# The 32x32 squares of a graph layer's output moved from SBUF to SBUF in sixteen transfers, with the row statistics one chunk later and the normalisation apart from them

## What was changed

Before, four transfers wrote a block's squares into a DRAM array, `pre_norm`, and a fifth read it back as `row_in`, four chunks later in SP's order. Now sixteen transfers of 32 KB go from `squares` straight to `row_in`, four behind each of the chunk loads 7, 8, 9 and 10 (chunks are counted from 0). DVE computes the statistics behind its chunk 11 (before: behind chunk 10, together with the normalisation), and normalises behind chunk 12; ACT normalises its half behind chunk 14 (before 12). The normalised rows are stored in the next block's loop, at its chunk 4, and the waits for free buffers stand where the buffers are written. The first pass through the loop of layer 2 is unrolled for SP, ACT and DVE. `squares` is laid out by tiles of 128 nodes.

```diff
-    SPREAD_AT = 8
-    GATHER_AT = 12
-    NORM_READY_AT = 10
-    NORM_AT = 12
-    OUT_AT = CHUNKS - 1
+    SPREAD_AT = 7
+    STATS_AT = 11
+    SHIFT_AT = 12
+    NORM_AT = 14
+    OUT_AT = 4
...
-        squares = sb("squares", [P, HALVES, BLOCK])
+        squares = sb("squares", [P, TILES, HALVES, P])
...
-            def spread_squares(b):
-
-
-                sp.wait_ge(squares_ready, HALVES * (b + 1))
-                for i in range(P // QUAD):
-                    at = pre_norm[b].rearrange("(g r) (f i c) -> i r f g c", r=QUAD, f=HALVES, c=QUAD)
-                    sp.dma_start(at[i],
-                                 squares[i * QUAD:(i + 1) * QUAD].rearrange("r f (g c) -> r f g c", c=QUAD)
-                                 ).then_inc(spread_stored, 16)
-
-            def gather_rows(b):
-                sp.wait_ge(spread_stored, 16 * (P // QUAD) * (b + 1))
-                sp.dma_start(row_in[:], pre_norm[b].rearrange("(t p) d -> p t d", p=P)
-                             ).then_inc(row_landed, 16)
+            def spread_squares(b, i):
+
+
+                if i == 0:
+                    sp.wait_ge(squares_ready, HALVES * (b + 1))
+                    if not isinstance(b, int):
+                        sp.wait_ge(norm_ready[0], b)
+                        sp.wait_ge(norm_ready[1], b)
+                groups = P // QUAD
+                for q in range(groups):
+                    at = row_in[q * QUAD:(q + 1) * QUAD].rearrange("r t (f i c) -> r t f i c",
+                                                                   f=HALVES, c=QUAD)
+                    squared = squares[i * QUAD:(i + 1) * QUAD, :, :, q * QUAD:(q + 1) * QUAD]
+                    sp.dma_start(at[:, :, :, i, :], squared).then_inc(row_landed, 16)
...
-                    if c == SPREAD_AT and layer == 1 and not first:
-                        spread_squares(b - 1)
-                    if c == GATHER_AT and layer == 1 and not first:
-                        gather_rows(b - 1)
-                    if c == OUT_AT and layer == 1 and not first:
-                        store_rows(b - 1)
+                    if c in range(SPREAD_AT, SPREAD_AT + P // QUAD) and layer == 1 and not first:
+                        spread_squares(b - 1, c - SPREAD_AT)
+                    if c == OUT_AT and layer == 1 and not first and not isinstance(b, int):
+                        store_rows(b - 2)
...
-            with sp.Fori(1, BLOCKS) as b:
+            load_block(1, 1)
+            with sp.Fori(2, BLOCKS) as b:
                 load_block(1, b)
+            store_rows(LAST - 1)
...
             def normalize(b):
+                if not isinstance(b, int):
+                    act.wait_ge(out_stored[1], 16 * b)
                 act.wait_ge(shift_ready, b + 1)
...
-                if layer == 1 and not first:
-                    act.wait_ge(out_stored[1], 16 * b)
...
-            def normalize(b):
-                dve.wait_ge(row_landed, 16 * (b + 1))
+            def statistics(b):
+                dve.wait_ge(row_landed, 16 * MOVES * (b + 1))
...
+
+            def normalize(b):
                 dve.wait_ge(rstd_ready, b + 1)
...
+                if not isinstance(b, int):
+                    dve.wait_ge(out_stored[0], 16 * b)
                 for j in range(PAIR):
...
-                    if layer == 1 and not first and c == NORM_READY_AT:
+                    if layer == 1 and not first and c == STATS_AT:
+                        statistics(b - 1)
+                    if layer == 1 and not first and c == SHIFT_AT:
                         normalize(b - 1)
...
-                if layer == 1 and not first:
-                    dve.wait_ge(spread_stored, 16 * (P // QUAD) * b)
-                    dve.wait_ge(out_stored[0], 16 * b)
```

More of the change, by code:

```diff
@@ L14, with graph_resnorm_kernel @@
 EPS = 1e-5
-def graph_resnorm_kernel(nc, adj_t, x_t, x_rows, w1, w2, b1, b2, ident, h_t, pre_norm, out):
+def graph_resnorm_kernel(nc, adj_t, x_t, x_rows, w1, w2, b1, b2, ident, h_t, out):
     BLOCKS, CHUNKS = adj_t.shape[:2]
@@ L38, in graph_resnorm_kernel @@
     QUAD = 32
+    MOVES = (P // QUAD) ** 2
     TURN_AT = 1
-    SPREAD_AT = 8
-    GATHER_AT = 12
-    NORM_READY_AT = 10
-    NORM_AT = 12
-    OUT_AT = CHUNKS - 1
+    SPREAD_AT = 7
[3 more added lines that the diff above has]
+    OUT_AT = 4
     SELF_AT = 11
@@ L154, in graph_resnorm_kernel @@
         squares_ready = sem("squares_ready")
-        spread_stored = sem("spread_stored")
         row_landed = sem("row_landed")
@@ L448, in _ @@
             split_block(1, 0, first=True)
-            with act.Fori(1, BLOCKS) as b:
+            split_block(1, 1)
+            with act.Fori(2, BLOCKS) as b:
                 split_block(1, b)
-            act.wait_ge(out_stored[0], 16 * LAST)
+            for pair in range(2):
+                act.wait_ge(out_stored[pair], 16 * LAST)
             act.wait_ge(shift_ready, LAST + 1)
@@ L541, in turn_squares @@
                     dve.wait_ge(resid_ready, HALVES * b + half + 1)
-                    nc.vector.transpose(squares[:, half, :],
-                                        act_t[:, half, :]).then_inc(squares_ready, 1)
+                    nc.vector.transpose(squares[:, :, half, :], act_t[:, half, :].rearrange(
+                        "p (t n) -> p t n", n=P)).then_inc(squares_ready, 1)
             def residual_piece(piece, half):
@@ L656, in _ @@
             split_block(1, 0, first=True)
-            with dve.Fori(1, BLOCKS) as b:
+            split_block(1, 1)
+            with dve.Fori(2, BLOCKS) as b:
                 split_block(1, b)
@@ L678, in _ @@
                                         op=ALU.pow).then_inc(rstd_ready, 1)
+            pool.wait_ge(norm_ready[1], LAST)
             for piece in range(2):
@@ L885 @@
     h_t = nc.dram_tensor("h_t", arrays["x_t"].shape, F32).ap()
-    pre_norm = nc.dram_tensor("pre_norm", (blocks - 1, BLOCK, d), F32).ap()
     out = nc.dram_tensor("out", (blocks, 2, P, BLOCK // P // 2, d), F32, kind="ExternalOutput").ap()
-    graph_resnorm_kernel(nc, h_t=h_t, pre_norm=pre_norm, out=out, **ins)
+    graph_resnorm_kernel(nc, h_t=h_t, out=out, **ins)
     got = run_bass_kernel_spmd(nc, [arrays], core_ids=[0]).results[0]["out"]
```

## The program it belongs to

```python
def _graph_conv(feats, adj, W, b):
    agg = adj @ feats
    cat = jnp.concatenate([feats, agg], axis=-1)
    return jax.nn.relu(jnp.einsum('nd,df->nf', cat, W) + b)
h = _graph_conv(x, adj, W1, b1)
out = jax.nn.relu(_graph_conv(h, adj, W2, b2) + h)
x = _layernorm(x + out, axis=-1)      # eps 1e-5, no scale or shift
```

## The kernel as it stood

| | before |
|---|---|
| time, median of 3 | 804.77 us (804.16 to 805.07) |
| the profiled execution's own time | 803.54 us |
| its span in the profile | 801.7 us |
| PE busy | 792.4 us (99%) |
| DVE busy | 425.7 us (53%) |
| ACT busy | 343.6 us (43%) |
| POOL busy | 8.8 us (1%) |
| all traffic | 172.29 MB, mean 215 GB/s |
| granted TensorE clock | 0.998 of full speed |

### One profiled run, no edit

One profiled execution on the slowest core, in us unless ns is written; L12 is line 12 of the kernel. 1 busy time (PEld: TensorE's weight loads), 2 busy tenths in 40 slices (PEclk: granted clock), 3 DMA queues, 4 the chain that ended last, 5 costly groups with the idle time before them and its releaser, 6 DMA issues.

```text
span 801.7 us, 10358 instructions
## 1 busy us (share of the span) xinstructions
PE 792.4 (99%) x3591; PEld 658.3 (82%) x3591; DVE 425.7 (53%) x487; ACT 343.6 (43%) x365; POOL 8.8 (1%) x14
## 2 busy tenths in 40 slices
PE   9999999999999999999999999999999999999997
PEld 7888888888888888888888888887888888887876
DVE  6854444444454354544544556546565654656563
ACT  6744444444444444444435334343443434333441
POOL 0000000000000000000000000000000000000000
PEclk9999999999999999999999999999999999999999
DMA  9964655546546464464655667696876768687661
GB/s 334 390 234 160 214 176 176 195 157 209 184 156 211 157 209 157 168 224 159 207 171 211 208 169 260 253 287 235 257 262 181 260 248 284 235 262 258 180 248 47
DMA packets 82513, 172.29 MB, mean 215 GB/s; under 512 B 35008, under 2 KB 40256, under 8 KB 82496
## 3 DMA queue, kind: packets, MB, share of 16 engines
q1 hardware_dynamic: 81920, 171.53, 62.7%
q10 hardware_dynamic: 576, 0.52, 0.2%
HBM read 159.98 MB, written 12.06 MB: 215 GB/s over the span
## 4 chain that ended last, share of the span: by engine, by line
issue 97%; PE 2%; DVE 1%; POOL 0%; POOLq 0%; ACT 0%; DVEq 0%
PE acc L690 1%; PE acc L692 1%; PE acc L691 1%; POOL rstd L677 0%; DVE feat_lo L463 0%; DVE chunk_lo L463 0%; POOLq L58 0%; DVE stats L554 0%; POOL rstd L682 0%; ACT norm L385 0%; POOLq L675 0%; DVE act_t L526 0%; DVE last_stats L557 0%; DVE norm L600 0%; DVE var_eps L559 0%
## 5 line engine op out<-in xcount | busy, mean ns | idle before, releaser
L463 DVE TENSOR_TENSOR chunk_lo<-raw,chunk_hi 128x1024 fp32r<-128x1024 f32 (+1 forms) x260 | 312.0, 1207 | 288.5 <-ACT chunk_hi L315 287.0
L315 ACT ACTIVATE chunk_hi<-raw 128x1024 fp32r<-128x1024 f32 x252 | 267.1, 1060 | 394.2 <-PE acc L692 341.3
L690 PE MATMUL acc<-chunk_hi,z_hi 128*128 128x512 f32 (+1 forms) x520 | 201.3, 387 | 2.2 <-DVE chunk_lo L463 2.1
L691 PE MATMUL acc<-chunk_lo,z_hi 128*128 128x512 f32 (+1 forms) x520 | 200.7, 386 | 0.0
L692 PE MATMUL acc<-chunk_hi,z_lo 128*128 128x512 f32 (+1 forms) x520 | 200.6, 386 | 0.0
L690 PE MATMUL acc<-chunk_hi,x_hi 128*128 128x512 f32 x510 | 198.5, 389 | 0.0
L691 PE MATMUL acc<-chunk_lo,x_hi 128*128 128x512 f32 x510 | 198.5, 389 | 0.0
L692 PE MATMUL acc<-chunk_hi,x_lo 128*128 128x512 f32 x510 | 198.4, 389 | 0.0
L690 PEld LDWEIGHTS acc<-chunk_hi,z_hi 128*128 128x128 f32 x520 | 97.7, 188 | 23.9 <-DVE chunk_lo L463 4.5
L692 PEld LDWEIGHTS acc<-chunk_hi,z_lo 128*128 128x128 f32 x520 | 97.7, 188 | 19.6
L691 PEld LDWEIGHTS acc<-chunk_lo,z_hi 128*128 128x128 f32 x520 | 97.7, 188 | 19.6
(11 more groups left out here) (75 smaller groups left out, 363.9 us busy)
## 6 DMA issues: line engine op xcount, KB each, us to landing
raw<-adj_t SPq DMA_DIRECT2D x252, 512.0 KB, 3.4
feat_raw<-x_t SPq DMA_DIRECT2D x8, 512.0 KB, 4.7
h_t<-act_t SPq DMA_DIRECT2D x8, 512.0 KB, 3.7
feat_raw<-h_t SPq DMA_DIRECT2D x8, 512.0 KB, 5.6
res_h<-h_t SPq DMA_DIRECT2D x8, 512.0 KB, 4.9
res_x<-x_t SPq DMA_DIRECT2D x8, 512.0 KB, 5.7
pre_norm<-squares SPq DMA_DIRECT2D x28, 128.0 KB, 4.7
row_in<-pre_norm SPq DMA_DIRECT2D x7, 512.0 KB, 6.8
```

The lines of the kernel that those rows point to most:

```text
L315: nc.scalar.activation(chunk_hi[c % RING][:], raw[c % RING][:], ACT.Copy).then_inc(hi_ready, 1)
L463: return nc.vector.tensor_tensor(out=out_lo, in0=src, in1=hi.bitcast(F32), op=ALU.subtract)
L690: nc.tensor.matmul(dst, sh, mh, start=start, stop=False, skip_group_check=resumed)
L691: nc.tensor.matmul(dst, sh, ml, start=False, stop=False, skip_group_check=resumed)
```

## On the chip

The edit saved 0.57% of the run time.

The changed kernel takes 799.75 us (median of 6 runs, 799.52 to 799.82) against 804.74 us for the kernel before (6 runs, 803.6 to 805.07): 5.0 us less, a ratio of 0.9943 with a 95% interval of 0.9931 to 0.9954. The two profiled executions differ by less, 803.54 against 799.80 us, since the profiled one of before was quicker than any of these six (803.6 at least). The spans show where these 3.7 us went.

The account below looks back on a forecast made before the run. PE was taken to bound the kernel, with only its holes waiting for DVE's chunk_lo to win: 2.1 to 4.5 us, taken as 2.3. So 804.77 - 2.3 = 802.5 us, range 801.2 to 804.6 us.

Parts of the forecast that it names:

- What bounds the kernel, and where something could be won: PE, busy 792.4 of 801.7 us; in layer 2 it waits only for DVE's chunk_lo, so only these holes can be won.
- The size of the holes: Layer 2: PE waits 2.1 us in three waits, its weight loads 4.5 us in six; 2.3 us taken as the gain.
- The sum: Whole kernel: 804.77 - 2.3 = 802.5 us, from a possible gain between 2.1 and 4.5 us.
- The starting point: Time of the kernel before, 804.77 us, from which the 2.3 us gain was subtracted.
- The cause: DVE's waits in the last block, 1.61 us for rows and 1.12 us for GpSimd, make the next chunk_lo late.
- Traffic: Layer 2 blocks: the change also drops 512 KB of DRAM reads per block; no time was given for it.
- Sixteen issues instead of five: SP's transfer issues: sixteen in place of five, but smaller, and SP mostly waits; little cost expected.
- The strongest way to the other side: Tiny transfers delay ACT's chunk loads; PE waits over 1 us in each of seven blocks, about 808 us; slower: 0.10.
- GpSimd's 1/sqrt hidden behind the next chunk: Layer 2, DVE's chain: hiding it behind chunk 12 removes DVE's wait for GpSimd, 1.12 us in the last block.

## Review

### Why the prediction was right in direction and wrong in size

The prediction was 802.5 us, with 801.2 as the lower end of its range; the kernel took 799.75 us.

**What bounds the kernel, and where something could be won: right.** PE is busy for 99% of the span, no matmul was added or removed, and in layer 2 PE waited only for DVE's `chunk_lo`. These waits are gone after the change.

**The size of the holes: wrong, and this is the term that failed.** Two rows priced the same holes: PE's matmuls waited 2.1 us in three waits, its weight loads 4.5 us in six. The sum took 2.3 us, near the lower, reasoning that the loads' waits were partly covered by matmuls. Only about 1 us of them was. The starts of the matmuls price the holes directly: in the last block one starts 1.31 us after its predecessor and the next 0.33 us after that, where 0.23 is normal, so 1.2 us are lost; summed in the same way, the six holes cost 3.5 us. Profile against profile the change won 3.7 us (803.54 - 799.80). The idle row of the matmuls hides the overlap of their recorded durations, and three holes did not show in it at all. On the rating of PE the Trainium skill, "Perfetto Trace Analysis", section "Identifying the Most-Contended Engine", says that matmul busy time is no good measure of how near to its limit a kernel is, since pipelined instructions look smaller in the trace than they are, and points to LDWEIGHTS, the weight loads. The trace agrees that it is no good measure: PE's busy time fell by 1.5 us (792.4 to 790.9) where the span fell by 3.7. But here a matmul looks larger, not smaller: 0.39 us where the next starts after 0.23.

**The starting point: the rows came from an unusually quick execution.** They are from one of 803.54 us, while the median of before was 804.74. The sum subtracted holes of the one from the time of the other. The changed kernel has no holes and its profiled execution lies at its median; so another 1.2 us is gained at the median, 5.0 in all. That these 1.2 us are larger holes of the same kind is inferred, not seen in a trace; it fits that the kernel before spread over 4.35 us on one chip (803.1 to 807.45), and over less than 0.5 us each the three kernels in which DVE does clearly less between the `chunk_lo` of chunks 10 and 11 (the change, the new places with the scratch array, and shift and normalisation moved alone).

**The cause: right in substance, loose in its parts.** The prediction blamed DVE's two waits behind chunk 10, for the rows and for GpSimd. The main cause of the 5.0 us is the length of DVE's chain, the time from the start of the `chunk_lo` of chunk 10 to the start of that of chunk 11, work and waits alike. The change cut it from 8.04 to 2.84 us in the last block, and the direct transfers are not needed for that. The old length had used up DVE's whole lead over PE, so that a late load of chunk 10 became a hole. With shift and normalisation moved by one chunk and everything else as before, scratch array and wait for rows included, the kernel took 799.65 us. With the normalised rows alone moved (0.65 us of work, both waits kept) it took 801.10 us, 3.0 less than the kernel before; with that work done twice 809.83 us, 5.7 more. By the last block of each trace, with the times of the whole kernels:

| start of chunk_lo 10 to start of chunk_lo 11 | kernel | time |
|---|---|---|
| 8.75 us | before, normalised rows twice | 809.83 us |
| 8.04 us | before | 804.11 to 805.55 us by the chip |
| 7.49 us | before, normalised rows later | 801.10 us |
| 6.33 us | direct route, statistics and normalisation in their old places | 800.05 us |
| 6.13 us | before, shift and normalisation later | 799.65 us |
| 2.84 us | the change | 799.75 us |

Below some 6 us nothing more is won. How much is lost above depends on a second thing, which the prediction's sum did not have: how late the load of chunk 10 lands. The chain of the kernel before was nearly as long in every block, but its holes were not. The blocks of its trace, in the order of their holes:

| start of chunk_lo 9 to that of 10 | start of chunk_lo 10 to that of 11 | hole: wait of the weight load |
|---|---|---|
| 2.72 us | 7.92 us | none |
| 2.86 us | 8.09 us | 0.17 us |
| 3.09 us | 8.11 us | 0.42 us |
| 3.13 us | 8.10 us | 0.46 us |
| 3.68 us | 8.11 us | 1.01 us |
| 3.70 us | 8.12 us | 1.04 us |
| 4.04 us | 8.04 us | 1.35 us |

2.72 us is what PE takes for a chunk. In the six blocks with a hole ScalarE's `chunk_hi` 10 waited last for its load, in the block without one for PE. DVE's lead over PE is limited, as ScalarE can write a `chunk_hi` buffer only when PE is done with the chunk four before. In all eight traces, 56 blocks, the weight load waited by what the time from the start of `chunk_lo` 8 to that of `chunk_lo` 11 had above 13.5 us, within 0.02 us, and hardly at all (under 0.08 us) below 13.6 us. Three chunks at PE's pace are 8.2 us, so the lead is worth 5.3 us. A chain of 8.1 us in place of 2.72 uses all of it, and every further delay of chunk 10 is a hole; a chain of 6.3 us leaves 1.7 us for late loads. That fits the direct route with statistics and normalisation in their old places, whose trace just reached the limit in two blocks (13.57 us), and the same kernel with 512 KB more to read, with waits of 0.47 and 0.36 us in the two blocks in which `chunk_lo` 10 came 4.90 and 4.80 us after `chunk_lo` 9.

The change had far more in hand than it needed: either the new places alone (with the scratch array put back, 799.56 us) or the direct route alone (800.05 us) closes the holes, so the gains of the two do not add.

**Traffic: no term of its own, but not without a part.** In the direct route with the old places, 512 KB more to read in each block, behind the load of chunk 12, left the time at 800.14 us against 800.05. Late loads of chunk 10 made the size of the holes, though, and the direct route delays them more: `chunk_lo` 10 comes 3.9 to 4.7 us after `chunk_lo` 9, before 2.7 to 4.0. With the same new places ScalarE waited 26.9 us for chunk loads in layer 2 with the direct transfers, and 13.3 us with the scratch array. What makes the load late was not tested; no run took traffic away and left DVE's chain at 8.1 us.

**Sixteen issues instead of five: harmless, but not smaller.** The prediction called the issues smaller. SP's timeline after the change shows the four groups of a block:

```profile
749.65 2.59 SPq L246 DMA_DIRECT2D row_in<-squares  x4
752.50 0.38 SPq L202 DMA_DIRECT2D raw<-adj_t  x1
752.93 2.55 SPq L246 DMA_DIRECT2D row_in<-squares  x4
...
758.02 2.56 SPq L246 DMA_DIRECT2D row_in<-squares  x4
760.83 0.39 SPq L202 DMA_DIRECT2D raw<-adj_t  x1
761.26 2.55 SPq L246 DMA_DIRECT2D row_in<-squares  x4
```

Each takes 0.61 us (median) for a quarter of the bytes, where one into DRAM took 0.64; the block's sixteen occupy SP for 10.3 us, the four before 5.1 us. The prediction also expected SP mostly to wait, but here SP is behind: the load of chunk 10 is issued at 760.83 us, 5.6 us after DVE was done with its buffer (755.23); before the change it was 3.7 us (761.41 against 757.74). The strongest way to the other side, late chunks on ScalarE with PE waiting, came in its first half: chunk 10 is later than before in each of the seven blocks. PE did not wait, as DVE's chain is now so short: from `chunk_lo` 8 to `chunk_lo` 11 it is 10.25 us at most, against the 13.5 at which PE would wait. Over the whole of layer 2 ScalarE's waits for chunk loads fell from 43.4 to 26.9 us.

**GpSimd's 1/sqrt hidden behind the next chunk: only in part.** DVE still waits 0.90 us for it in each block, because it takes twice as long there (1.96 in place of 1.01 us, see the last section). The wait lies where DVE has slack.

### What to carry to other kernels

Where one engine serves a stream that the bottleneck lives on, keep work that waits for another engine apart from the work that needs its answer, with a piece of the stream between: here one wait and three small operations moved by one place were worth as much as a new route for all the data. Price a hole in PE by the start times of its matmuls (3.5 us here), not by the idle row of the matmuls (2.1 us) or of the weight loads (4.5 us), and compare it with a time of the same execution. Where such holes differ from block to block, look for a second delay that adds to the first. Before rebuilding transfers, try the move that only changes places.

### What was not expected of the hardware

GpSimd's 1/sqrt on 128 x 4 numbers, in the last block of the kernel before, where DVE stands still meanwhile:

```profile
773.88 1.01 POOL L677 TENSOR_TENSOR rstd<-var_eps,minus_half 128x4 f32<-128x4 f32 x1 [46.45 <-DVE var_eps L593]
```

and after the change, where DVE runs a `chunk_lo` from 772.99 to 774.22:

```profile
773.13 1.96 POOL L683 TENSOR_TENSOR rstd<-var_eps,minus_half 128x4 f32<-128x4 f32 x1 [45.20 <-DVE var_eps L595]
```

It took 1.01 us in one and 1.96 in the other, and in the kernel with only DVE's shift and normalisation moved the seven took 1.95 to 1.96 us too, with DVE's `feat_lo` beside them. With the direct transfers and the statistics and normalisation in their old places, where DVE stands still, the seven took 1.01 to 1.02 us. The Trainium skill, "SBUF — State Buffer", section "Who interferes with whom", says that a DVE instruction with two SBUF inputs contends with a GpSimd instruction that reads SBUF, and calls the port pair an exclusive lock. Both `chunk_lo` and `feat_lo` have two such inputs and started just ahead; the trace agrees, as the operation ended 0.87 us after DVE's (775.09 against 774.22), near the 1.01 us that it needs alone. DVE was not held up in turn: with only shift and normalisation moved, the next `chunk_lo`, with two such inputs too, ran from 772.98 for its usual 1.22 us while GpSimd's operation was still in execution (771.98 to 773.93), so a lock that excludes either side is not borne out there. The extra 0.95 us cost the kernel nothing here.

The kernels with holes also vary more from run to run: 3.1 us (808.23 to 811.33) with the work doubled and 2.2 us (799.99 to 802.18) with it moved in part, against 0.3 us for the change (799.52 to 799.82). Within a trace it is the lateness of chunk 10's load that varies; that this also makes the difference between runs is inferred. The clock can have a part: the slowest run of the kernel before (807.45 us) had a mean granted clock of 0.996, its others 0.998 to 1.000, and in the trace with the work doubled the clock fell to 0.52 for 2 us behind a hole of 2.4 us and 0.63 for the next 2 us.
